# Hybrid transformer block: column sum of the QKV weights on GpSimd, value bias added to the value rows, lo parts of the projection weights in two halves

### What is the reference?

```python
x = x + attn_a(layernorm(x), Wqkv, bqkv, Wo, bo)   # 4 x 256 x 512, one head of 128
x = x + ffn(layernorm(x))                          # 512 -> 512, int4 weights, scale, zero, bias
x = x + attn_b(layernorm(x), wq, wk, wv, wo)       # 32 heads of 16, rotary, causal
x = x + ffn(layernorm(x))

def attn_a(x, Wqkv, bqkv, Wo, bo):
    q, k, v = split(einsum('bsc,cf->bsf', x, Wqkv) + bqkv)
    attn = softmax(einsum('bqd,bkd->bqk', q, k) / sqrt(d))
    return einsum('bqd,dc->bqc', einsum('bqk,bkd->bqd', attn, v), Wo) + bo
```

### What does the change do?

The column sum of Wqkv over its four blocks is added up on GpSimd (CW, three additions of 128x384), and one float32 matmul with ones sums it over the partitions. For that the raw Wqkv tile moves to memory that the raw weights of the second attention use later, so that the first of those waits. The value bias is loaded as a row onto all partitions and added on GpSimd to the value part of each of the eight tiles (VB, 128x128); BC, BM and BO fall away. The lo part of a weight pair (WL) is made by two instructions of 128x512 in place of one of 128x1024. All other steps keep their order; CW is put ahead of CS, and each VB behind its QE.

```diff
-    ("D", "x", 1, 1), ("D", "bqkv"), ("BC",), ("D", "x", 1, 0), ("CE",), ("Z", 0, 0), ("LN", 1, 1, 1), ("Z", 0, 1),
-    ("LN", 1, 1, 0), ("D", "wo1"), ("QE", 0, 0), ("BM",), ("QE", 0, 1), ("QS",), ("RS", 1, 1), ("D", "xt", 1, 1),
-    ("QT", 0), ("D", "bias_o"), ("BO",), ("BA", 1, 0, 0), ("XH", 1, 1), ("QC", 0), ("Z", 1, 1), ("BA", 1, 1, 1),
...
+    ("LN", 1, 0, 0), ("RS", 1, 0), ("D", "x", 1, 1), ("D", "bqkv"), ("D", "x", 1, 0), ("CE",), ("Z", 0, 0),
+    ("LN", 1, 1, 1), ("Z", 0, 1), ("LN", 1, 1, 0), ("D", "wo1"), ("QE", 0, 0), ("VB", 0, 0), ("QE", 0, 1),
+    ("VB", 0, 1), ("QS",), ("RS", 1, 1), ("D", "xt", 1, 1), ("QT", 0), ("D", "bias_o"), ("BA", 1, 0, 0), ("XH", 1, 1),
...
-    bank_of, before, owner, pool, turn = {}, {}, [None] * BANKS, range(BANKS), BANKS - 1
+    bank_of, before, owner, pool, turn = {}, {}, [None] * BANKS, range(BANKS), BANKS
...
-        low = ExitStack()
-        wqkv_raw = sb("wqkv_raw", [P, KT, 3 * DA], F32, low)
-        low.close()
...
+        low = ExitStack()
+        wqkv_raw = sb("wqkv_raw", [P, KT, 3 * DA], F32, low)
+        low.close()
...
-        ones = sb("ones", [P, P], F32R)
+        ones = sb("ones", [P, P], F32)
...
+                        sp.dma_start(bias_v, bqkv[2 * DA:3 * DA].partition_broadcast(P)).then_inc(here, 16)
...
+                elif k == "CW":
+                    kt = st[1]
+                    pool.wait_ge(loaded["wqkv", kt], 16)
+                    if kt == 1:
+                        pool.wait_ge(loaded["wqkv", 0], 16)
+                    else:
+                        pool.wait_ge(done["CW"], kt - 1)
+                    nc.gpsimd.tensor_tensor(col_sum, wqkv_raw[:, 0] if kt == 1 else col_sum, wqkv_raw[:, kt], ALU.add
+                                            ).then_inc(done[k], 1)
+                elif k == "VB":
+                    b, t = st[1:]
+                    pool.wait_ge(loaded["bqkv",], 32)
+                    pool.wait_ge(done["QE"], upto("QE", b, t))
+                    v = qkv(b, t)[:, 2 * DA:3 * DA]
+                    nc.gpsimd.tensor_tensor(v, v, bias_v, ALU.add).then_inc(done[k], 1)
...
-                        pool.wait_ge(done["BO"], 1)
+                        pool.wait_ge(loaded["bias_o",], 16)
...
-                    m, part = st[1], slice(2 * st[2], 2 * st[2] + 2)
+                    m = st[1]
                     pool.wait_ge(done["WH"], upto("WH", *st[1:]))
-                    nc.gpsimd.tensor_tensor(wb_lo[:, m, part], wb_raw[:, m, part],
-                                            wb_hi[:, m, part].bitcast(F32), ALU.subtract).then_inc(done[k], 1)
+                    for kt in (2 * st[2], 2 * st[2] + 1):
+                        last = nc.gpsimd.tensor_tensor(wb_lo[:, m, kt], wb_raw[:, m, kt], wb_hi[:, m, kt].bitcast(F32),
+                                                       ALU.subtract)
+                    last.then_inc(done[k], 1)
...
-                elif k == "BC":
-                    act.wait_ge(loaded["bqkv",], 16)
-                    act.wait_ge(ones_ready, 1)
-                    nc.scalar.activation(bias_v, ones[:].bitcast(F32), ACT.Identity, scale=bqkv_c[:, 2:3]
-                                         ).then_inc(done[k], 1)
...
+                    if m == 0:
+                        act.wait_ge(done["QL"], KT)
+                        act.wait_ge(done["CW"], KT - 1)
...
-                elif k == "BO":
-                    dve.wait_ge(loaded["bias_o",], 16)
-                    dve.wait_ge(done["BM"], 1)
-                    nc.vector.tensor_tensor(bias_o[:], bank(bank_of["BM",]), bias_o[:], ALU.add).then_inc(done[k], 1)
...
+                        dve.wait_ge(done["VB"], B * NT)
...
-                    pe.wait_ge(ones_ready, 1)
-                    pe.wait_ge(done["QL"], KT)
-                    ps = take(st)[:, 0:3 * DA]
-                    for kt in range(KT):
-                        nc.tensor.matmul(ps, ones[:], wqkv_lo[:, kt], start=kt == 0, stop=False)
-                        last = nc.tensor.matmul(ps, ones[:], wqkv_hi[:, kt], start=False, stop=kt == KT - 1)
-                    last.then_inc(done[k], 1)
-                elif k == "BM":
-                    pe.wait_ge(loaded["wo1",], 16)
-                    pe.wait_ge(done["BC"], 1)
-                    nc.tensor.matmul(take(st), bias_v, wo1[:], start=True, stop=True).then_inc(done[k], 1)
+                    pe.wait_ge(done["CW"], KT - 1)
+                    nc.tensor.matmul(take(st)[:, 0:3 * DA], ones[:], col_sum, start=True, stop=True).then_inc(done[k], 1)
...
+                    pe.wait_ge(done["VB"], last_of(("VB", st[1], 0), ("VB", st[1], 1)))
```

More of the change, by code:

```diff
@@ L232 @@
 ]
-READ_BY = {"WT": "WC", "T": "TL", "CS": "CE", "BM": "BO", "QA": "QE", "QT": "QC", "SA": "AE", "ET": "EC", "OA": "OC", "WA": "WD",
+READ_BY = {"WT": "WC", "T": "TL", "CS": "CE", "QA": "QE", "QT": "QC", "SA": "AE", "ET": "EC", "OA": "OC", "WA": "WD",
            "F": "FD", "PJ": "RO", "VP": "VV", "MT": "M2", "PV": "NA", "WO": "OD"}
@@ L388, in hybrid_block_kernel @@
         loaded = {st[1:]: sem("loaded_" + "_".join(map(str, st[1:]))) for st in PLAN if st[0] == "D"}
-        consts_ready, consts_cleared, v_ones, ln_consts, ones_ready = (
-            sem(n) for n in ("consts", "cleared", "v_ones", "ln_consts", "ones"))
+        consts_ready, consts_cleared, v_ones, ln_consts = (sem(n) for n in ("consts", "cleared", "v_ones", "ln_consts"))
         parts_stored = [sem(f"parts_stored{i}") for i in range(2)]
@@ L560, in _ @@
             nc.gpsimd.memset(minus_half[:], -0.5).then_inc(ln_consts, 1)
-            nc.gpsimd.memset(TR[:, 0:P], 1.0).then_inc(ln_consts, 1)
+            nc.gpsimd.memset(ones[:], 1.0).then_inc(ln_consts, 1)
             pool.wait_ge(consts_cleared, 2)
@@ L568, in _ @@
             pool.wait_ge(ln_consts, 2)
-            nc.gpsimd.tensor_tensor(ones[:], TR[:, 0:P], TR[:, 0:P], ALU.mult).then_inc(ones_ready, 1)
             pool.wait_ge(v_ones, V_SLOTS - 1)
@@ L703, in _ @@
                     b = st[1]
-                    act.wait_ge(loaded["bqkv",], 16)
+                    act.wait_ge(loaded["bqkv",], 32)
                     act.wait_ge(done["QS"], 1)
@@ L818, in _ @@
                 elif k == "QS":
-                    dve.wait_ge(loaded["bqkv",], 16)
+                    dve.wait_ge(loaded["bqkv",], 32)
                     nc.vector.tensor_scalar(bqkv_c[:, 3:4], bqkv_c[:, 0:1], float(DA) ** -0.5, None, ALU.mult
```

### What did one profiled run look like?

How to read it: one execution, slowest core, us unless ns; L and a number is a source line. 1 busy time by engine, 2 the same in 40 slices (tenths; PEclk the granted TensorE clock), 3 DMA queues, 4 the chain that set the end, 5 groups by cost and what they waited for, 6 DMA issues and landing times.

```text
span 262.5 us, 6355 instructions
## 1 busy us (share of the span) xinstructions
PE 251.3 (96%) x2288; PEld 210.7 (80%) x2288; DVE 227.7 (87%) x416; ACT 142.3 (54%) x237; POOL 181.8 (69%) x226
## 2 busy tenths in 40 slices
PE   6989999999989999999999999999999999999993
PEld 3867888898979897887897899888788887777683
DVE  2879888777989999998799789989999899887896
ACT  4477798635274455457352658663437475266340
POOL 3185899999997929899759697466378554563371
PEclk9999999999999999999999999999999999999999
DMA  6999940502752846466048236563535525110204
GB/s 192 314 369 387 384 118 2 120 0 62 172 130 61 181 133 164 114 145 122 2 112 201 54 109 141 124 159 86 146 100 126 124 61 123 42 42 4 81 0 160
DMA packets 29110, 33.93 MB, mean 129 GB/s; under 512 B 4056, under 2 KB 20632, under 8 KB 29080
## 3 DMA queue, kind: packets, MB, share of 16 engines
q1 hardware_dynamic: 29080, 33.54, 47.3%
HBM read 25.00 MB, written 8.39 MB: 127 GB/s over the span
## 4 chain that ended last, share of the span: by engine, by line
PE 74%; DVE 8%; POOL 7%; issue 4%; ACT 3%; DMA 2%; SPq 1%; DVEq 0%; POOLq 0%; ACTq 0%
PE psum L964 12%; PE psum L966 11%; PE psum L965 11%; PE psum L1143 9%; PE psum L1128 6%; PE psum L1106 5%; PE psum L1058 4%; PE psum L1059 4%; PE psum L1130 3%; PE psum L1104 2%; PE psum L988 2%; ACT E L776 2%; PE psum L1048 2%; DMA X<-L_attn_a_x 2%; POOL X L606 2%
## 5 line engine op out<-in xcount | busy, mean ns | idle before, releaser
L633 POOL TENSOR_SCALAR_AFFINE_SELECT E<-E 128x512 f32<-128x512 f32 x64 | 40.4, 656 | 36.4 <-ACT E L776 36.2
L776 ACT ACTIVATE E<-psum 128x1536 f32<-128x1536 f32 x32 | 46.3, 1448 | 30.6 <-PE psum L1143 16.3
L913 DVE TENSOR_REDUCE nmax<-psum 128x4 f32<-128x512 f32 (+1 forms) x64 | 59.4, 944 | 1.9 <-PE psum L1106 1.8
L964 PE MATMUL psum<-XT_lo,wb_hi 128*128 128x256 f32 x128 | 37.5, 293 | 0.9 <-DVE XT_lo L839 0.9
L965 PE MATMUL psum<-XT_hi,wb_lo 128*128 128x256 f32 x128 | 36.2, 282 | 0.0
L966 PE MATMUL psum<-XT_hi,wb_hi 128*128 128x256 f32 x128 | 36.1, 282 | 0.0
L964 PE MATMUL psum<-wb_lo,XT_hi 128*128 128x256 f32 (+1 forms) x96 | 32.6, 340 | 0.1
L640 ACT ACTIVATE parts<-SH 128x512 bf16<-128x512 f32 x32 | 19.9, 626 | 21.8 <-POOL SH L626 12.6
L966 PE MATMUL psum<-wb_hi,XT_hi 128*128 128x256 f32 (+1 forms) x96 | 30.6, 319 | 0.0
L965 PE MATMUL psum<-wb_hi,XT_lo 128*128 128x256 f32 (+1 forms) x96 | 30.6, 319 | 0.0
L1106 PE MATMUL psum<-QK 128*128 128x128 bf16 x256 | 28.9, 220 | 0.2 <-DVE nmax L913 0.2
(11 more groups left out here) (119 smaller groups left out, 667.7 us busy)
## 6 DMA issues: line engine op xcount, KB each, us to landing
qk_parts<-parts SPq DMA_DIRECT2D x16, 384.0 KB, 2.8
QK<-qk_parts SPq DMA_DIRECT2D x32, 192.0 KB
QK<-qk_parts SPq DMA_DIRECT2D x32, 128.0 KB
X<-L_attn_a_x SPq DMA_DIRECT2D x8, 256.0 KB, 5.9
QK<-qk_parts SPq DMA_DIRECT2D x32, 64.0 KB
out<-X SPq DMA_DIRECT2D x6, 256.0 KB, 2.2
wb_raw<-L_attn_b_wk SPq DMA_DIRECT2D x1, 1024.0 KB, 10.1
wb_raw<-L_attn_b_wv SPq DMA_DIRECT2D x1, 1024.0 KB, 11.8
```

The lines of the kernel that those rows point to most:

```text
L633: last = nc.gpsimd.affine_select(out=e, in_=e, compare_op=ALU.is_ge, fill=0.0, base=0, pattern=[[0, GH], [1, P]], channel_multiplier=-1)
L776: nc.scalar.activation(E[:, n % 2], bank(3, 3), ACT.Exp, scale=float(HD) ** -0.5).then_inc(done[k], 1)
L913: nc.vector.tensor_reduce(nmax[:, u % 2, g::NG, t], (bank(1, 2) if t else bank(0)).rearrange("p (h k) -> p h k", h=GH), AX, ALU.max, negat ...
L964: nc.tensor.matmul(out_, stat[0], mov[1], start=first, stop=False)
```

### How long did it take before?

| what | before |
|---|---|
| median of three runs | 264.28 us (263.5 to 264.4) |
| the profiled execution's time, its span | 264.26 us, 262.5 us |
| TensorE busy in the span | 251.3 us (96%) |
| VectorE busy | 227.7 us (87%) |
| GpSimd busy | 181.8 us (69%) |
| ScalarE busy | 142.3 us (54%) |
| TensorE busy, 0 to 12 us and 12 to 25 us | 9.40 and 11.38 us |
| TensorE and GpSimd busy, 36 to 50 us | 14.00 and 13.19 us |
| TensorE and GpSimd busy, 60 to 75 us | 14.91 and 14.27 us |
| TensorE's idle time on steps of VectorE at line 839 | 0.9 us and 0.9 us, one wait each |
| mean granted TensorE clock | 0.998 of full speed |

### What was predicted before the run?

TensorE was taken to bound the kernel, busy from about 21 to 240 us. The start gave about 0 us; two overlapping GpSimd delays counted as the larger, near 1.9 us, of which 1.6 was taken: 265.9 us, range 264.3 to 267.3.

### Did it help?

The edit cost 2.5% of the run time.

The changed kernel took 270.84 us, median of five runs (269.93 to 271.61), against 264.28 us before: a ratio of 1.0248, 95% interval 1.0225 to 1.0272. The span of the profiled execution grew from 262.5 to 268.9 us. TensorE's work hardly changed (252.4 us busy after 251.3); what grew is its idle time. GpSimd's busy time went from 181.8 to 191.7 us.

The account below looks back on a forecast made before the run.

Parts of the forecast that it names:

- The removed matmuls are worth nothing, since TensorE waits after them anyway: At the start: TensorE sat idle 1.27 us until 15.29 us for VectorE's rescaled rows, so removing matmuls gives about 0 us.
- The three column-sum additions fall into GpSimd's idle time and are free: At the start, on GpSimd: the three additions fall into its idle time before 11.7 us; no cost was counted.
- The first four value-bias additions cost nothing: Ahead of GpSimd's dense stretch: the prediction has no term for them, pricing only four additions inside it at 1.6 us.
- GpSimd's dense stretch grows by 1.9 us through four additions and five halved lo parts: GpSimd, 27.7 to 53.6 us: 1.6 us of additions plus 0.75 of halving, less 0.44 slack, about 1.9 us late.
- the 0.3 us that were taken off for later pauses: After the dense stretch: of near 1.9 us only 1.6 was taken, as GpSimd's later pauses may swallow a little.
- The late step is handed on, by way of the chain, to TensorE's wait near 79 us: The last-ending chain follows GpSimd from 54 to 71 us, then VectorE to TensorE's wait, passing on near 1.9 us.
- The direct wait of TensorE for a lo part: First projection, reached by TensorE at about 49.6 us: would wait some 0.9 us for its lo part; overlaps the chain's delay.
- the bound of the changed stretch: Start bound by TensorE's wait for VectorE's rescaled rows, about 0 us; dense stretch bound by GpSimd, about 1.9 us late.

### Why was the prediction right in its direction and wrong in its size?

The prediction was 265.9 us, range 264.3 to 267.3; the kernel took 270.84. The direction (slower) and the engine (GpSimd) were right. The loss is 6.6 us where 1.6 were forecast.

**The main cause is the value bias on GpSimd.** With this part alone taken back, the kernel took 266.49 us, a ratio of 1.0070 (1.0041 to 1.0098) to the kernel before, where the whole change has 1.0248. At GpSimd's first rotary step, where its dense stretch ends, this part accounts for 5.3 us of lag (60.64 against 55.35 us). By the places of the same steps in the two traces, 1.55 us of it is there by TensorE's transposes of batch 1, a further 2.15 by GpSimd's first lo part (its subtraction for the first weight pair of the second attention), and 1.59 comes from there to the rotary step. The first is mostly TensorE's clock in that trace, the second the place in the queue, the third the amount of work.

Point by point:

- *The removed matmuls are worth nothing, since TensorE waits after them anyway.* They gave nothing, and one of them was worth something where it stood, ahead of the wait: the step put the term at nothing and did not ask what the longer wait does. With the bias matmul gone and the start late, TensorE's pause before the transposes of batch 0 grew from 1.27 to 2.55 us. The granted clock in 12 to 20 us was then 0.79: matmuls of 384 columns followed each other at 0.32 us, at 1.2 GHz, in place of 0.17 at 2.4 GHz. The way to the transposes of batch 1 took 7.03 us, 1.37 more than before. With four unread matmuls in the gap the clock of the traced execution stayed at 1.00 and this way took 5.94 us, so some 1.1 us of it is the clock. The Trainium skill, "TensorE: Matmul & The Clock Gate", section "What's actually happening", has the same two levels and puts an idle array at the lower one; the trace agrees, with starts 0.32 us apart behind the pause and 0.17 us apart from 20.8 us on. But the fall is not in every execution, nor is it the main cause: an execution of the changed kernel at a mean clock of 1.000 still took 269.93 us.
- *The three column-sum additions fall into GpSimd's idle time and are free.* The idle time was real; the step missed that VectorE was working beside it. Its subtraction of 128x384 went from 0.56 to 1.07 us and the transposes came 1.31 us late. A kernel that makes the three additions and never reads them stretched VectorE just so (0.97 us, and 1.83 for two of 128x256 that had been 0.4 each when alone); with the additions gone the subtraction was back at 0.56. The Trainium skill, "SBUF — State Buffer", section "Who interferes with whom", says that a VectorE instruction with two SBUF inputs contends with a GpSimd instruction that reads SBUF. The trace agrees: beside GpSimd's additions two of VectorE's subtractions took 1.83 us and behind them 0.75, while a statistics step, with one input, took 0.68 us at 29.91 us beside a GpSimd subtraction and 0.66 to 0.69 elsewhere. That does not hold for every step with one input: those of the unpacking, on int32, stretched. Where the bias was back on its old way, this late start of 1.11 us ran through to the rotary step (1.32 us late). With the queue and the pause repaired and the additions gone too, two executions at a mean clock of 1.000 took 267.12 and 267.16 us, where the kernel that kept them took 268.84, so they are worth about 1.7 us there.
- *The first four value-bias additions cost nothing.* The sum counts only the four in the dense stretch; for the others it has no term and gives no reason. GpSimd did have slack there, 2.41 us ahead of its first lo part. This is the largest of the missed terms, 2.14 us. An engine that, as in this program, takes its steps in order waits at the first that is not ready: GpSimd waited 3.1 us in all for VectorE's rescaled rows ahead of these additions, the statistics of batches 1 and 2 behind them moved from 14.05 to 18.21 and from 20.84 to 28.24 us, and the second lot then ran beside VectorE's int4 unpacking and slowed both. With the unread matmuls in and the additions of both batches moved behind those steps, with no work removed, the first lo part started at 26.06 us in place of 29.47, and the kernel took 268.84 us, 2.0 less than the changed one.
- *GpSimd's dense stretch grows by 1.9 us through four additions and five halved lo parts.* About right: from the first lo part to the rotary step it took 31.17 us after 29.38, 1.79 more, and counted from the statistics behind that lo part (27.74 us before, 32.09 after), as the forecast does, 2.26 more; a wait of 0.69 us ahead of them was used up. But the 0.3 us that were taken off for later pauses did not come: TensorE's wait near 85 us was as late as the rotary step. The halves are in it as read: with whole lo parts the rotary step came 0.71 us earlier, though the time, 270.58 us, does not show it, as that trace has a wait of 0.90 us for a load near 124 us that the changed kernel's has not.
- *The late step is handed on, by way of the chain, to TensorE's wait near 79 us.* Right. TensorE is late there by 6.65 us, GpSimd at the rotary step by 6.61. The direct wait of TensorE for a lo part, forecast at 0.9 us, did not show; it waited 0.85 and 0.56 us for normalized rows of batch 0 instead, whose statistics stood in the same GpSimd queue.

So the step that failed is the bound of the changed stretch: the start was put down as slack, at about 0 us, and only the dense stretch was priced. The late start, the clock and the queue together added 4.8 us before the dense stretch began. In it GpSimd had only 0.69 and 0.44 us of idle time before, and none after, so these 4.8 us were handed on together with its own growth: the lag was 6.61 us at its end and 6.65 at TensorE's wait.

What stays open: repairs at the start do not add up. The unread matmuls alone gave 270.46 us, moving batch 1's additions alone 270.56, both 270.11; and after the full reordering about 1 us of lag came back inside the dense stretch. A part of what repairs won was lost in a wait of TensorE for one load of the second attention (QK<-mrow) near 120 to 125 us: 0.73 us with the value bias back on its old way, 0.90 with whole lo parts, 0.86 with batch 1's additions moved, 0.3 with the unread matmuls, with or without that move, 0.6 with the full reordering, none in the kernel before and the changed one. Why this load comes late in some kernels was not tested. Also not isolated is the load of the bias row ahead of a tile of x. In both kernels without the column-sum additions VectorE waited 1.5 and 2.0 us for that tile, which it did not in the kernel before, but the load was never moved by itself.

### What carries over to other kernels?

Slack on an engine is not slack for any work: ask what the new step waits for, what stands behind it in the same queue, and which other engine runs beside it and reads the same memory. A step whose input comes late belongs behind the steps that are ready, even if its own length is small. A removed instruction ahead of a wait can still cost, as it makes TensorE's pause longer. And a gain at the start is to be followed up to the end, as another wait can take it.

### What did the runs show of the hardware?

- The clock of TensorE fell in some executions of a kernel and not in others. In the traced ones the granted clock in 12 to 20 us was 0.79 to 0.88 behind pauses of 1.82, 2.04, 2.42, 2.46, 2.55 and 2.57 us, and 1.00 behind pauses of 0.47, 0.48, 1.27, 1.67 and 1.69 us. But three executions of the kernel with a traced pause of 0.48 us had a mean clock of 0.994 in all, like those with a fall, and two of the four of the kernel with a traced pause of 2.04 us had 1.000. The table by stretches gives the busy time of each engine (PE, PEld, DVE, ACT, POOL), then the granted clock. The changed kernel, 12 to 20 us:

```profile
12.00:20.00 8.00, 5.45 (x23) 4.78 (x22) 5.09 (x13) 3.65 (x8) 4.83 (x11) 0.79 1.04 332
```

The kernel with the value bias on its old way, the same stretch, where the pause was 1.67 us:

```profile
12.00:20.00 8.00, 6.33 (x31) 4.84 (x31) 6.17 (x15) 4.53 (x10) 5.68 (x11) 1.00 1.05 347
```

- Cutting a GpSimd instruction in two has a small price: by the groups of lines, sixteen lo parts of 128x512 took 20.6 us (1313 ns each), eight of 128x1024 took 19.1 us (2395 ns each).
- Short GpSimd steps stretch too beside a busy VectorE: the power step on 128x2 took 0.71 us when undisturbed and up to 1.67 us beside the unpacking.
